# A four-layer conditional residual kernel: x3 turned in 32x32 blocks by VectorE and moved by two engines, with the front work of a pair laid out anew

## What was changed

The four 128x128 transposes per half (`turn_x3`) go. VectorE turns each half of x3 in 32x32 blocks straight from PSUM into `x3b` (`x3_turn`). Sixteen copies of 32x128 elements, eight by VectorE and eight by ScalarE, bring the blocks to their place in `x3_raw`, which shares its memory with `x3t` (`x3_move`). ScalarE then rounds from there and VectorE splits in two operations, now with a wait between them. V takes 264 columns rather than 256, x3 8 fewer. Router, low-rank turn and the first tail come earlier in `fill`; the first four base steps of each output half are issued together ahead of the half's sign steps, after a wait for the first drain operation alone; V and three x3 steps stand between steps 3 and 4. VectorE does the route ahead of the drain of the first half. The second half of y goes to r1 instead of r0.

```diff
@@ -50,7 +50,8 @@
     NPV = NEXT + 2 * RL
 
 
-    NV = 256
+    NV = 264
+    BLK = 32
     V0 = NPV - NV
     PX = D - V0
     A0 = PX + E
...
@@ -221,6 +224,12 @@
 
         def y_half(yh):
             return yt[:, 4 * yh:4 * yh + 4]
+
+        def quadrant(h, i, j):
+
+            src = x3b[BLK * i:BLK * i + BLK, :].rearrange("p (k j c) -> p k j c", k=KT // 2, j=4)[:, :, j, :]
+            at_c = BLK * (i % 2)
+            return x3_raw[BLK * j:BLK * j + BLK, 4 * h:4 * h + 4, 3 * (i // 2), at_c:at_c + BLK], src
 
         def in4(ps):
             return ps[:, :].rearrange("p (k n) -> p k n", k=4)
...
@@ -463,56 +473,54 @@
                 w = cuts[c + 1] - cuts[c]
                 hi(bs[:, cuts[c]:cuts[c + 1]], set_ps[0][c][:, 0:w]).then_inc(p_hi_ok, 1)
 
+            def x3_move(t, h):
+                act.wait_ge(x3b_ok, 2 * t + h + 1)
+                for i in range(4):
+                    for j in range(2, 4):
+                        dst, src = quadrant(h, i, j)
+                        ins = nc.scalar.activation(dst, src, ACT.Copy)
+                ins.then_inc(moved_act, 1)
+
             def x3t_hi(t, h):
-                act.wait_ge(x3t_done, 2 * t + h + 1)
-                hi(x3t[:, 4 * h:4 * h + 4, 1:3, :],
-                   r1[:, :].rearrange("p (k b n) -> p k b n", k=4, b=2)).then_inc(x3t_hi_ok, 1)
-
-            def x3_out(t, h):
-                act.wait_ge(x3_done, 2 * t + h + 1)
-                if h == 0:
-                    nc.scalar.activation(x3n[:, :], c_ps[0][:, :], ACT.Copy).then_inc(x3n_ok, 1)
-                else:
-                    act.wait_ge(x3t_done, 2 * t + 1)
-                    nc.scalar.activation(x3n[:, 0:HALF - PX], c_ps[1][:, 0:HALF - PX], ACT.Copy)
-                    nc.scalar.activation(x3n[:, HALF - PX:HALF], r0[:, 0:PX], ACT.Copy).then_inc(x3n_ok, 1)
+                act.wait_ge(moved_dve, 2 * t + h + 1)
+                act.wait_ge(moved_act, 2 * t + h + 1)
+                hi(x3t[:, 4 * h:4 * h + 4, 1:3, :], x3_raw[:, 4 * h:4 * h + 4, 0:4:3, :]).then_inc(x3t_hi_ok, 1)
 
             def iteration(t, back, prefetch):
                 q = t - 1
                 if back:
                     y_hi(t, 0, r2)
+                    y_hi(t, 1, r1)
+                    x3_move(q, 1)
                     x3t_hi(q, 1)
-                    y_hi(t, 1, r0)
                 for s in range(STEPS):
-                    if s == 15:
-                        x3t_hi(t, 0)
                     if back and s % 2 == 1:
                         to_sign(q if s + AHEAD < STEPS else q + 1, (s + AHEAD) % STEPS)
-                    if s == 6:
+                    if s == 4:
                         act.wait_ge(low_t_done, t + 1)
                         hi(low_t[:, :], r1[:, 0:P]).then_inc(low_hi_ok, 1)
-                    if s == 9:
+                    if prefetch and s == 6:
+                        a_hi(t + 1)
+                    if s == 8:
                         act.wait_ge(route, 11 * t + 2)
                         nc.scalar.activation(ex[:, :], top[:, 0:1], ACT.Exp, scale=-1.0, bias=top[:, 1:2])\
                             .then_inc(ex_ok, 1)
-                    if s == 12:
+                    if s == 10:
                         act.wait_ge(gt_done, t + 1)
                         hi(gt_hi[:, :], r2[:, 0:P]).then_inc(gt_hi_ok, 1)
-                    if s == 13:
-                        if prefetch:
-                            act.wait_ge(a_lo_ok, t + 2)
-                        x3_out(t, 0)
+                    if s == 12:
+                        x3_move(t, 0)
+                    if s == 14:
+                        x3t_hi(t, 0)
                     for k in q_at.get(s, []) if not back else []:
                         q_upper(k)
-                    if prefetch and s == 10:
-                        a_hi(t + 1)
-                x3_out(t, 1)
 
             iteration(0, False, True)
             with act.Fori(1, PAIRS - 1) as t:
                 iteration(t, True, True)
             iteration(PAIRS - 1, True, False)
 
+            x3_move(PAIRS - 1, 1)
             to_sign(PAIRS - 1, 5)
             x3t_hi(PAIRS - 1, 1)
             to_sign(PAIRS - 1, 7)
...
@@ -629,7 +638,7 @@
             for s in range(0, AHEAD, 2):
                 to_sign(0, s)
             y_lo(0, 0, r2)
-            y_lo(0, 1, r0)
+            y_lo(0, 1, r1)
             q_diagonal(0)
             for k in q_first:
                 q_lower(k)
@@ -639,12 +648,31 @@
                 rows = bs[RL:2 * RL, cuts[c]:cuts[c + 1]]
                 lo(rows, set_ps[0][c][RL:2 * RL, 0:w], rows).then_inc(p_lo_ok, 1)
 
+            def x3_turn(t, h):
+                dve.wait_ge(x3_done, 2 * t + h + 1)
+                if h == 1 or not (isinstance(t, int) and t == 0):
+                    dve.wait_ge(moved_act, 2 * t + h)
+                    dve.wait_ge(moved_dve, 2 * t + h)
+                if h == 0:
+                    nc.vector.transpose(x3b[:, :], c_ps[0][:, :]).then_inc(x3b_ok, 1)
+                else:
+                    nc.vector.transpose(x3b[:, 0:HALF - PX], c_ps[1][:, 0:HALF - PX])
+                    nc.vector.transpose(x3b[:, HALF - PX:HALF], r0[:, 0:PX]).then_inc(x3b_ok, 1)
+
+            def x3_move(t, h):
+                dve.wait_ge(x3b_ok, 2 * t + h + 1)
+                for i in range(4):
+                    for j in range(2):
+                        dst, src = quadrant(h, i, j)
+                        ins = nc.vector.tensor_copy(dst, src)
+                ins.then_inc(moved_dve, 1)
+
             def x3t_lo(t, h):
                 dve.wait_ge(x3t_hi_ok, 2 * t + h + 1)
                 tiles = slice(4 * h, 4 * h + 4)
-                ps = r1[:, :].rearrange("p (k b n) -> p k b n", k=4, b=2)
-                lo(x3t[:, tiles, 0:4:3, :], ps, x3t[:, tiles, 1:3, :])
-                lo(x3t[:, tiles, 4:6, :], ps, x3t[:, tiles, 1:3, :]).then_inc(x3t_lo_ok, 1)
+                lo(x3t[:, tiles, 4:6, :], x3_raw[:, tiles, 0:4:3, :], x3t[:, tiles, 1:3, :]).then_inc(x3t_copy, 1)
+                dve.wait_ge(x3t_copy, 2 * t + h + 1)
+                lo(x3t[:, tiles, 0:4:3, :], x3_raw[:, tiles, 0:4:3, :], x3t[:, tiles, 1:3, :]).then_inc(x3t_lo_ok, 1)
 
             def pick_low(t):
 
@@ -695,7 +723,7 @@
 
             def finish_half(q, h, banks, out_sb, last=False):
 
-                n = 4 * (2 * q + h)
+                n = 4 * (2 * q + h) + 4
                 dve.wait_ge(slice_used, STEPS * q + KT * (h + 1))
                 if not last:
                     dve.wait_ge(stored, 16 * (2 * q + h))
@@ -721,34 +749,38 @@
                 q = t - 1
                 if back:
                     y_lo(t, 0, r2)
-                    y_lo(t, 1, r0)
+                    y_lo(t, 1, r1)
+                    x3_turn(q, 1)
+                    x3_move(q, 1)
                     x3t_lo(q, 1)
                 for s in range(STEPS):
                     if back and s % 2 == 0:
                         to_sign(q if s + AHEAD < STEPS else q + 1, (s + AHEAD) % STEPS)
+                    if s == 1:
+                        pick_low(t)
                     if s == 4:
-                        pick_low(t)
-                    if s == 6:
                         dve.wait_ge(low_hi_ok, t + 1)
                         rows = low_t[2 * RL:3 * RL, :]
                         lo(rows, r1[2 * RL:3 * RL, 0:P], rows).then_inc(low_lo_ok, 1)
-                    if back and s == 7:
-                        finish_half(q, 0, back_ps, out_sb)
-                    if s == 8:
+                    if prefetch and s == 6:
+                        a_lo(t + 1)
+                    if s == 7:
                         route_top(t)
-                    if s == 9:
                         route_gates(t)
-                    if s == 12:
+                        if back:
+                            finish_half(q, 0, back_ps, out_sb)
+                    if s == 10:
                         dve.wait_ge(gt_hi_ok, t + 1)
                         lo(gt_lo[:, :], r2[:, 0:P], gt_hi[:, :]).then_inc(gt_lo_ok, 1)
-                    if prefetch and s == 13:
+                    if prefetch and s == 10:
                         make_g(t + 1)
-                    if s == 15:
+                    if s == 11:
+                        x3_turn(t, 0)
+                        x3_move(t, 0)
+                    if s == 14:
                         x3t_lo(t, 0)
                     for k in q_at.get(s, []) if not back else []:
                         q_lower(k)
-                    if prefetch and s == 10:
-                        a_lo(t + 1)
                 if back:
                     finish_half(q, 1, back_ps, out_sb)
 
@@ -860,6 +894,8 @@
             def v_step(t, k):
 
                 if k == 0:
+                    if not (isinstance(t, int) and t == 0):
+                        pe.wait_ge(x3b_ok, 2 * t)
                     pe.wait_ge(y_lo_ok, 2 * t + 2)
                     pe.wait_ge(a_lo_ok, t + 1)
```

(81 more changed lines are left out.)

## What the kernel has to compute

```python
def _L0(x):                       # labeler's low-rank update
    base = einsum('bsi,oi->bso', x, W)
    low = einsum('bsi,bir->bsr', x, lora_A[labeler_index])
    return base + einsum('bsr,or->bso', low, lora_B_w) * 0.5
def _L1(x):                       # one 64x64 matrix per sample, over tokens
    return einsum('bct,bcd->bdt', x, weights[condition])
def _L2(x):                       # 8 experts, the best 2 per token
    logits = einsum('btd,ed->bte', x, Wr) + one_hot(language) * 5.0
    topw, topi = top_k(logits, 2)
    gates = sum(one_hot(topi, 8) * softmax(topw)[..., None], axis=-2)
    h = einsum('btd,erd->bter', x, A)
    return einsum('btd,od->bto', x, W) + 2.0 * einsum('bter,bte,eor->bto', h, gates, B)
def _L3(x):                       # a sign matrix per sample, 1024x1024, from a mask
    output = einsum('bsi,io->bso', x, W.T) + b
    diff = einsum('bsi,bio->bso', x, (2 * mask - 1).astype(x.dtype))
    return output + diff * coeff[:, None, None]
x = x + _L0(x); x = x + _L1(x); x = x + _L2(x); x = x + _L3(x)
```

## Where the time went without the edit

| What | Value |
|---|---|
| median of 3 runs | 720.44 us |
| profiled execution, its time | 719.44 us |
| profiled execution, its span | 717.6 us |
| TensorE matmuls busy | 711.7 us (99%) |
| VectorE busy | 380.0 us (53%) |
| ScalarE busy | 250.4 us (35%) |
| ScalarE rounding of a 128x512 half of x3t (L384) | 598 ns |
| VectorE first drain operation (L702), 128x512 | 686 ns |
| VectorE split of y (L529), 128x512 | 692 ns |
| VectorE route operations of 1 to 8 columns (L663 to L690) | 160 to 291 ns each |
| mask slice: size, issue to landing | 512 KB, 5.5 us |
| DMA engines, mean of the steady slices | 7 to 8 tenths busy |
| granted TensorE clock | full in all 40 slices |

### Profiler output for the unedited kernel

The page is one execution under the profiler, slowest core; times in us unless marked ns, Lnnn a source line. Parts: engine busy times, 40 slices in busy tenths (PEclk is TensorE's granted clock), DMA queues, the critical chain, the costliest instruction groups (busy, mean ns, idle before and its releaser), DMA issues.

```text
span 717.6 us, 11343 instructions
## 1 busy us (share of the span) xinstructions
PE 711.7 (99%) x3702; PEld 619.6 (86%) x3702; DVE 380.0 (53%) x776; ACT 250.4 (35%) x366; POOL 11.5 (2%) x17
## 2 busy tenths in 40 slices
PE   8999999999999999999999999999999999999998
PEld 7999999888888888888888888888888888888887
DVE  5621316756454555555555656555555555556555
ACT  5411215524242424333433334332424242424234
POOL 5100000000000000000000000000000000000000
PEclk9999999999999999999999999999999999999999
DMA  9400247587878878787968787878777778787794
GB/s 332 132 31 29 78 128 249 175 275 250 275 262 265 263 238 291 237 287 226 298 216 300 228 288 246 271 253 267 262 259 255 258 263 271 253 271 253 230 345 180
DMA packets 89517, 170.21 MB, mean 237 GB/s; under 512 B 9762, under 2 KB 14754, under 8 KB 89506
## 3 DMA queue, kind: packets, MB, share of 16 engines
q1 hardware_dynamic: 89218, 169.68, 71.7%
q10 hardware_dynamic: 288, 0.40, 0.2%
HBM read 161.66 MB, written 8.39 MB: 237 GB/s over the span
## 4 chain that ended last, share of the span: by engine, by line
PE 96%; DVE 3%; DMA 0%; ACT 0%; issue 0%; POOL 0%; DVEq 0%; POOLq 0%
PE d_base L926 24%; PE c L891 22%; PE d_m L935 16%; PE r L814 7%; PE r L866 6%; PE c L814 5%; PE r L857 4%; PE c L907 3%; PE d_base L814 2%; PE r L920 2%; PE c L905 1%; DVE q_lo L529 1%; PE c L926 1%; PE r L902 1%; PE r L935 1%; DMA m_raw<-in_w 0%
## 5 line engine op out<-in xcount | busy, mean ns | idle before, releaser
L452 ACT ACTIVATE sign<-mask_in 128x1024 fp32r<-128x1024 int32 x124 | 129.5, 1058 | 226.5 <-DMA mask_in<-in_mask 226.5
L926 PE MATMUL d_base<-q_hi,x3t 128*128 128x512 f32 (+1 forms) x496 | 195.8, 398 | 0.0
L891 PE MATMUL c<-pv_hi,yt 128*128 128x456 f32 (+1 forms) x512 | 182.4, 389 | 0.0
L615 DVE TENSOR_SCALAR sign<-mask_in 128x1024 fp32r<-128x1024 int32 x124 | 84.2, 690 | 127.8 <-DMA mask_in<-in_mask 127.3
L935 PE MATMUL d_m<-sign,x3t 128*128 128x512 f32 x480 | 149.2, 392 | 0.0
L891 PEld LDWEIGHTS c<-pv_hi,yt 128*128 128x128 f32 x512 | 96.2, 188 | 20.5
L926 PEld LDWEIGHTS d_base<-q_hi,x3t 128*128 128x128 f32 x496 | 92.7, 188 | 19.1 <-DVE out_sb L711 3.7
L935 PEld LDWEIGHTS d_m<-sign,x3t 128*128 128x128 f32 x480 | 90.1, 188 | 20.2
L891 PE MATMUL c<-pv_lo,yt 128*128 128x512 f32 (+1 forms) x256 | 97.5, 381 | 0.0
L926 PE MATMUL d_base<-q_lo,x3t 128*128 128x512 f32 (+1 forms) x248 | 96.4, 389 | 0.0
L711 DVE SCALAR_TENSOR_TENSOR out_sb<-d_m,coeff_sb,out_sb 64x512 f32<-64x512 f32 x120 | 90.0, 750 | 5.3
(11 more groups left out here) (127 smaller groups left out, 754.6 us busy)
## 6 DMA issues: line engine op xcount, KB each, us to landing
mask_in<-in_mask SPq DMA_DIRECT2D x248, 512.0 KB, 5.5
x_in<-in_x SPq DMA_DIRECT2D x16, 512.0 KB, 5.7
out_x<-out_sb SPq DMA_DIRECT2D x30, 256.0 KB, 5.4
q_raw<-in_w3t SPq DMA_DIRECT2D x8, 512.0 KB, 5.5
last_mask<-in_mask SPq DMA_DIRECT2D x8, 512.0 KB, 8.7
m_raw<-in_m2ext SPq DMA_DIRECT2D x7, 580.0 KB, 9.4
a_raw<-in_labelers SPq DMA_DIRECT2D x30, 128.0 KB, 2.1
m_raw<-in_w SPq DMA_DIRECT2D x6, 512.0 KB, 3.3
```

The lines of the kernel that those rows point to most:

```text
L452: nc.scalar.activation(sign[:, s % RING, :, :], mask_in[:, s % RING, :, :], ACT.Copy, scale=2.0, bias=-1.0).then_inc(sign_odd, 1)
L615: nc.vector.tensor_scalar(sign[:, s % RING, :, :], mask_in[:, s % RING, :, :], 2.0, -1.0, ALU.mult, ALU.add).then_inc(sign_even, 1)
L891: ins = mm(c_ps[h][:, 0:n_cols], yt[:, k, a, :], b[:, k, cols], start=(k == 0 and n == 0), stop=False)
L926: ins = mm(ps, x3t[:, k, a:a + 2, :].rearrange("p b n -> p (b n)"), b[:, k, cols], start=(k == 0 and n == 0), stop=(k == KT - 1 and n == 2))
```

## Timing with the edit

The kernel now needs 2.1% more time.

| Kernel | median of runs, us | lowest to highest | ratio to before, 95% interval |
|---|---|---|---|
| before | 720.22 (4 runs) | 719.31 to 720.74 | |
| after | 735.49 (4 runs) | 734.05 to 736.65 | 1.0212 [1.0191, 1.0234] |

The change made the kernel 2.1% slower. The profiled execution took 734.05 us, its span is 732.2 us.

What follows compares the result with a forecast made beforehand. TensorE was taken to bound the kernel, busy 99% of the span. 720.4 - 15.5 - 1.3 - 2 + 1.5 + 4 + 1 = 708.1 us, taken as 707.5 us, since the last pair may hide part of its wait; range 702 to 714 us.

Steps and rivals of the forecast that it cites:

- the ends: First and last pairs, where nothing covers the longer x3 path: perhaps 1 us late in the first, about 4 us in the last.
- The saving in the loop: TensorE, each of 15 loop turns: 1.03 us of transposes removed (15.5 us), 0.14 us at step 8's first base matmuls (2 us).
- three more groups of transposes: TensorE, first and last pairs: three further groups of four transposes removed, some 1.3 us.
- The allowance for the route: Route before the first half's drain: small operations, about 3.3 us, leave little spare; 0.1 us per pair allowed, 1.5 us.
- the second half of x3 would be ready by step 4: VectorE done some 11 us after step 15; TensorE needs x3's second half at step 4, after about 13 us, so it fits.
- the 280 ns: Eight 32x128 copies on each of two engines in parallel, priced at 0.28 us each, 2.2 us.
- The first pair: Nothing covers the longer x3 path there: x3's first half perhaps 1 us late.
- The last pair: Nothing covers the longer x3 path there: x3 about 4 us late for step 4, part of it possibly hidden.
- The way to the other side: Mask bursts and about 4 us more VectorE load per pair: TensorE waits over 1.3 us each, about 723 us; slower 0.10.

## Review

### Why the prediction was wrong

The prediction said 707.5 us, 702 to 714, and faster with 0.86; 735.49 us was measured. Its line of thought was that 1.17 us a turn would go from TensorE's path, that the new work would fit beside it, and that the ends would pay some 5 us. Its sum misses the difference between the two profiled executions by 27 us: some 13 us in the 13 middle loop turns, some 9 us in the start with the first turn, some 5 us in the last turn and last pair.

**The main cause: the conversion of the next pair's labeler matrix had been moved ahead of the route.** The diff put it from step 10 to step 6 on ScalarE and VectorE, while its load still went out some 13.1 us into the turn, behind four mask loads, x and g. VectorE does what it has in its order, so the conversion held up the route, and the route, now ahead of the drain, held up the drain, and with it TensorE's step 8, by 1.2 us in each of these 13 turns. With the conversion put back behind the route, and nothing else changed, the kernel took 715.8 us instead of 735.5 us. With the drain put back ahead of the route and the conversion left where it was it took 720.0 us. The copies, the mask bursts and the earlier front work were there in both. What made the load land 16.4 us into the turn is not separated: four mask loads go out at once ahead of it, and its landing took 3.7 us (median) where it had taken 2.1 us before the change.

The Trainium skill states in "PSUM — Partial Sum Buffer", Engine vs sequencer instructions, that the queues of ScalarE and VectorE are strict first-in first-out. By that the trace agrees: VectorE made the low part of the labeler matrix first and touched the logits 1.44 us after the start of the matmul that they wait for, where it took 0.41 us with the conversion out of the way.

Point by point:

- **The saving in the loop (1.03 us of transposes and 0.14 us at step 8's start) was right.** With the waits out of it, a turn took 36.01 us where it had taken 37.28, 1.27 us less, against 1.17 us. Outside the loop turns the prediction took off three more groups of transposes, 1.3 us; 128 transposes went, four to a group, which leaves two groups beside the thirty of the 15 turns, some 1.0 us.
- **The allowance for the route is the step that failed.** The prediction saw that the route must end before the drain of the first output half, with little spare, and allowed 0.1 us per pair, 1.5 us in all. It measured 1.2 us a turn, some 16 us. The spare was judged rightly, 0.3 us between the end of the drain and the sign matmuls once the conversion was out of the way. But the sum for the route began at TensorE's matmul and did not ask what else the same diff had put ahead of the route on VectorE. The labeler conversion was not in the sum at all, nor was its load: SyncE spent 5.5 us on x, g and the labeler matrix behind the last of four mask issues, and the load then took 3.33 us in the turn whose chain was read.
- **That the second half of x3 would be ready by step 4 was right.** From the end of step 15 it took 10.6 us, for the 11 us forecast, TensorE came to step 4 after 12.4 us, for 13, and none of the 13 turns had a wait for it. The parts were a little off: copies of 217 ns on VectorE and 307 ns on ScalarE for the 280 ns that both were given.
- **The first pair was mis-sized: 1 us late, against 8.9 us longer until the second loop turn.** Three things stood in a row there: the labeler load ahead of the route (3.0 us back when the conversion was moved, counted from the first y matmul), then the last two tiles of the last matrix, which had come to stand behind the turn and the copies (1.7 us more when they went ahead of them too), and then the path of turn, copies, rounding and split, with nothing to hide it. This last share is argued from the waits and not shown by a run.
- **The last pair was mis-sized: 4 us late, against 6.7 us more from the fifteenth turn on, a turn's saving already taken off.** The wait for x3 itself was 3.7 us, near the 4 us. With VectorE's drain of the pair before put behind the last x3, this part became 4.8 us shorter (61.2 us for 66.0). Not in the sum were 1.3 us of waiting for the turn, which frees a bank that the last pair's signs need, and the lower clock after the waits, about 2.9 us.
- **The way to the other side named 723 us by bursts of masks and a VectorE that falls behind under its load.** The size of its wait, over 1.3 us in each pair, came close to the 1.2 us measured by luck: with the bursts and VectorE's load still there the waits went once the conversion was moved. The bursts may have a share as far as they made the labeler load land late; that was not tested.

The clock in the last pair of the kernel after, in stretches of its trace (length, busy us of PE, PEld, DVE, ACT, POOL, then granted clock, DMA share, GB/s):

```profile
712.00:719.00 7.00, 6.74 (x18) 5.30 (x19) 2.02 (x4) 5.61 (x6) 0.00 (x0) 0.57 0.56 209
719.00:724.00 5.00, 5.00 (x34) 4.54 (x33) 3.69 (x5) 0.00 (x0) 0.00 (x0) 1.00 0.01 3
```

and its chain in the same place:

```profile
712.26 1.65 PE c L952 x3
713.91 0.85 PE r L961 x2
714.76 1.28 PE c L952 x3
716.04 0.85 PE r L961 x2
716.90 1.28 PE c L952 x3
718.17 0.47 PE r L961 x2
718.65 0.68 PE c L952 x3
```

After waits of 1.3 and 3.7 us, three base matmuls took 1.65 and 1.28 us where they take 0.68, and two sign matmuls 0.85 us for 0.46. Full speed came back by 719 us. Over the first five groups that is 0.97 + 0.39 + 0.60 + 0.39 + 0.60 = 2.95 us, some 2.9 us. The granted clock was 0.57 in the stretch, mostly the lower of its two levels, 1.2 GHz for 2.4. In the kernel before it was 1.00 from 700 to 707 us. The y matmuls that open the first loop turn took 2.98 us where those of a later turn took 1.95, after 4.2 us of waiting and at a granted clock of 0.76 from 143 to 150 us. The Trainium skill describes these two levels in "TensorE: Matmul & The Clock Gate", Part 1, and says that activity releases the throttle; by that the trace agrees.

### What to carry to other kernels

When a diff reorders work on an in-order engine, list everything that now stands ahead of each operation on the critical path, with what each waits for and when its load is issued; here it was a small operation left out of the headline that stalled it. Where an edit saves time on the bound engine, test its parts one at a time: here one misplaced conversion hid 16 us of gain, and the same change with three pieces of work moved took 709.8 us, 1.4% less than before. In a software pipeline, cost the first and last stage by themselves, since nothing there covers a longer path; here TensorE came out of waits of 3.7 and 4.2 us at the lower clock.

### What was not expected of the hardware

- A short wait was paid again in the clock: 5.0 us of waiting in the last pair (1.3 and 3.7) were followed by about 2.9 us lost to slower matmuls, at a granted clock of 0.57 over 7 us.
- SyncE needs time to issue: from the end of the last of four mask issues (525.15 us) to the labeler load's going out (530.62 us) it was 5.5 us. In that time it issued one load of x, two of g and the first of a_raw, and ahead of each load of g and a_raw it read an index into a register (0.43 us of work on L259 and L265). The last load itself then took 3.33 us.
- A 32x128 float32 copy within SBUF took 217 ns on VectorE and 307 ns on ScalarE. The Trainium skill gives in "VectorE: DVE Perf Modes", The TRN2 errata, 224 cycles plus the number of elements at 1.2 GHz for ScalarE, 293 ns as an estimate for 128 elements; the trace is near it. VectorE's turn of 128x448 from PSUM took 0.65 us, and of the remaining 128x64 0.21 us.
